# Attention: value product ahead of the probabilities' transpose, the feed-forward layers' parts placed anew, first weights loaded in halves

### Which function is being tuned?

```python
def xattn(x, context, ...):                      # x 16x64x512, context 16x512x512, float32
    Q, K, V = x @ Wq1, x @ Wk1, x @ Wv1          # self attention, padded and causal
    energy = jnp.where(pad | causal, NEG_INF, jnp.einsum('bqd,bkd->bqk', Q, K))
    z = softmax(energy / np.sqrt(32)) @ V
    x = layer_norm(x + z, ln1_g, ln1_b)
    Q, K, V = x @ Wq2, context @ Wk2, context @ Wv2
    energy = jnp.where(pad, NEG_INF, jnp.einsum('bqd,bkd->bqk', Q, K))
    z = softmax(energy / np.sqrt(32)) @ V
    x = layer_norm(x + z, ln2_g, ln2_b)
    z = relu(x @ fc1_w + fc1_b) @ fc2_w + fc2_b
    return layer_norm(x + z, ln3_g, ln3_b)

x = x + xattn(_layernorm(x), context, ...)
x = x + state_space(_layernorm(x), ...)
x = x + experts(_layernorm(x), ...)
```

### What was edited?

In the prologue the two weights of the first product are loaded in four transfers, the first two 128-row blocks of each and then the other two, and TensorE runs the four products over the first blocks, then over the others. The last weight product of the cross attention goes from before the first tile's probabilities' transpose to behind the product of probabilities and values (`attend`). In a step the transposes of xn and x2 change places, and so do their copies on ScalarE; the values come before the probabilities' transpose; the first feed-forward layer is split into two halves with the context transposes, the values and the probabilities' transpose between them; the second layer's four parts are placed as (0, 1), (2), (3) where they were (0), (1), (2, 3). ScalarE's ReLU goes behind the copy of the transposed probabilities.

```diff
     def sync(sp):
-        for a in range(2):
-            sp.dma_start(wqT[a], w_view(d[f"wq{a + 1}T"])).then_inc(s_w[f"w{a}"], 16)
-            sp.dma_start(wkT[a], w_view(d[f"wk{a + 1}T"])).then_inc(s_w[f"w{a}"], 16)
-            if a == 0:
-                sp.dma_start(xres[:], d["x"].rearrange("(t p) n -> p t n", p=P)).then_inc(s_x, 16)
+        for h, ks in (("w0", slice(0, 2)), ("w0_rest", slice(2, KD))):
+            sp.dma_start(wqT[0][:, ks, :], w_view(d["wq1T"])[:, ks, :]).then_inc(s_w[h], 16)
+            sp.dma_start(wkT[0][:, ks, :], w_view(d["wk1T"])[:, ks, :]).then_inc(s_w[h], 16)
+        sp.dma_start(xres[:], d["x"].rearrange("(t p) n -> p t n", p=P)).then_inc(s_x, 16)
+        sp.dma_start(wqT[1], w_view(d["wq2T"])).then_inc(s_w["w1"], 16)
+        sp.dma_start(wkT[1], w_view(d["wk2T"])).then_inc(s_w["w1"], 16)
...
     def tensor(pe):
-        pe.wait_ge(s_w["w0"], 32)
-        for m in range(KD):
-            weight_product(0, m)
+        for h, ks in (("w0", (0, 1)), ("w0_rest", (2, 3))):
+            pe.wait_ge(s_w[h], 32)
+            for m in range(KD):
+                weight_product(0, m, ks)
...
             keys_that_count(0, 0)
-            weight_product(1, 3)
             probabilities_transposed(0)
             attend(0)
+            weight_product(1, 3)
             x1_transposed(0, 0)
...
         def step(t, q, more):
             cross_energies(t, q)
+            if more:
+                xn_transposed(t + 1)
             if t > 0:
                 x2_transposed(t - 1)
-            if more:
-                xn_transposed(t + 1)
             keys_that_count(1, t)
...
             if t > 0:
-                hidden(t - 1)
+                hidden(t - 1, (0, 1))
             contexts_transposed(t)
             if more:
+                values(t + 1)
                 probabilities_transposed(t + 1)
-                values(t + 1)
+            if t > 0:
+                hidden(t - 1, (2, 3))
+            if more:
                 attend(t + 1)
             cross_values(t)
             if t > 0:
-                feed_forward(t - 1, (0,))
+                feed_forward(t - 1, (0, 1))
             if more:
                 x1_transposed(t + 1, 1 - q)
             if t > 0:
-                feed_forward(t - 1, (1,))
+                feed_forward(t - 1, (2,))
             if more:
                 cross_queries(t + 1)
             if t > 0:
-                feed_forward(t - 1, (2, 3))
+                feed_forward(t - 1, (3,))
...
     def scalar(act):
...
             softmax(0, 0)
+            probabilities(0)
             weight_product(1, 3)
-            probabilities(0)
...
         def step(t, q, more):
+            if more:
+                copy_of(s_tr, 2 * t + 3, tT, B_TR, s_tT)
             if t > 0:
                 copy_of(s_tr2, t, uT, B_F, s_uT)
-            if more:
-                copy_of(s_tr, 2 * t + 3, tT, B_TR, s_tT)
...
-            if t > 0:
-                relu(t - 1)
             copy_of(s_cT_mm, t + 1, cT, B_C, s_c)
             if more:
                 probabilities(t + 1)
+            if t > 0:
+                relu(t - 1)
+            if more:
                 copy_of(s_tr, 2 * t + 4, tT, B_TR, s_tT)
```

More of the change, by code:

```diff
@@ L174, in attention @@
     rinv = [sb(f"rinv{n}", [P, 1]) for n in range(2)]
-    s_w = {k: sem("A_" + k) for k in ("w0", "w1", "v1", "rest", "ln")}
+    s_w = {k: sem("A_" + k) for k in ("w0", "w0_rest", "w1", "v1", "rest", "ln")}
     s_dk = [sem(f"A_ctx_dk{q}") for q in range(2)]
@@ L312, in tensor, with weight_product @@
     def tensor(pe):
-        def weight_product(a, m):
-            for k in range(KD):
+        def weight_product(a, m, ks=range(KD)):
+            for k in ks:
                 mm = nc.tensor.matmul(ps[:, 4 * a + m, :], wqT[a][:, k, m * P:(m + 1) * P], wkT[a][:, k, :],
                                       start=(k == 0), stop=(k == KD - 1))
-            mm.then_inc(s_wqk_mm, 1)
-        pe.wait_ge(s_w["w0"], 32)
-        for m in range(KD):
-            weight_product(0, m)
+            if KD - 1 in ks:
+                mm.then_inc(s_wqk_mm, 1)
+        for h, ks in (("w0", (0, 1)), ("w0_rest", (2, 3))):
+            pe.wait_ge(s_w[h], 32)
+            for m in range(KD):
+                weight_product(0, m, ks)
         pe.wait_ge(s_const, n_const[0])
@@ L329, in transposes, with widths_out @@
             mm.then_inc(s, 1)
-        def widths_out(bank, w, src, s):
-            for m in range(KD):
+        def widths_out(bank, w, src, s, ms=range(KD)):
+            for m in ms:
                 for k in range(KD):
@@ L336, in widths_out @@
                                           start=(k == 0), stop=(k == KD - 1))
-            mm.then_inc(s, 1)
+            if KD - 1 in ms:
+                mm.then_inc(s, 1)
         def xn_transposed(t):
@@ L423, in x2_transposed, with hidden @@
             transposes(B_F, x2, s_tr2)
-        def hidden(t):
+        def hidden(t, ms=range(KD)):
             pe.wait_ge(s_uT, t + 1)
-            widths_out(B_F, fc1, uT, s_f1_mm)
+            widths_out(B_F, fc1, uT, s_f1_mm, ms)
         def feed_forward(t, ks):
```

### What did one profiled run look like?

One profiled execution on the slowest core, in us unless ns is written; L12 is line 12 of the kernel. 1 busy time (PEld: TensorE's weight loads), 2 busy tenths in 40 slices (PEclk: granted clock), 3 DMA queues, 4 the chain that ended last, 5 costly groups with the idle time before them and its releaser, 6 DMA issues. The chain is left out here.

```text
span 1562.4 us, 20783 instructions
## 1 busy us (share of the span) xinstructions
PE 1466.5 (94%) x8080; PEld 1100.3 (70%) x8080; DVE 714.6 (46%) x1454; ACT 380.8 (24%) x788; POOL 295.3 (19%) x408
## 2 busy tenths in 40 slices
PE   7889999999688899999999898999999999999998
PEld 3555565586576778787777577767787787878776
DVE  0234444449988868666865633731121212112124
ACT  1121111154645344343433111000111111111110
POOL 1011111113352333323241301240000000000003
PEclk9999999999798999999999899999999999999999
DMA  9542226400100021222123227855675857667535
GB/s 368 217 162 108 108 108 246 172 1 1 41 8 1 24 74 52 68 61 68 41 68 114 69 68 280 304 192 178 247 288 207 295 210 285 248 248 286 211 146 162
DMA packets 129837, 235.72 MB, mean 151 GB/s; under 512 B 8170, under 2 KB 40938, under 8 KB 125156
## 3 DMA queue, kind: packets, MB, share of 16 engines
q1 hardware_dynamic: 121796, 214.21, 38.5%
q0 software_dynamic: 4864, 15.21, 2.8%
q10 hardware_dynamic: 3104, 5.31, 0.9%
HBM read 217.34 MB, written 18.94 MB: 151 GB/s over the span
## 5 line engine op out<-in xcount | busy, mean ns | idle before, releaser
L2225 PEld LDWEIGHTS psC<-C_hTs,C_w 128*128 128x128 f32 x1536 | 209.3, 190 | 6.7 <-issue 6.7
L2225 PE MATMUL psC<-C_hTs,C_w 128*128 128x160 f32 x1536 | 212.1, 300 | 0.0
L2431 DVE TENSOR_TENSOR C_hTs<-C_sl,psC 128x160 f32<-128x160 f32 x128 | 41.1, 321 | 208.7 <-ACT C_sl L2301 208.7
L2233 PE MATMUL psC<-C_w,C_hTs 128*128 128x512 f32 x256 | 114.1, 598 | 0.9 <-DVE C_hTs L2431 0.8
L1081 PE MATMUL psAB<-arena,w_in_a 128*128 128x128 f32 x768 | 108.8, 278 | 5.0 <-ACT arena L1322 5.0
L2154 POOL DMA_INDIRECT C_gathered<-expert_rows,C_slot_i x16 | 16.7, 1046 | 477.5 <-DMA expert_rows<-C_gathered 472.9
L2301 ACT ACTIVATE C_sl<-psC 128x160 f32<-128x160 f32 x128 | 38.9, 304 | 266.0 <-PE psC L2225 193.3
L1081 PEld LDWEIGHTS psAB<-arena,w_in_a 128*128 128x128 f32 x768 | 97.7, 194 | 8.3 <-ACT arena L1402 5.1
L335 PEld LDWEIGHTS psAB<-arena 128*128 128x128 f32 x768 | 89.7, 195 | 15.4 <-ACT arena L512 8.9
L335 PE MATMUL psAB<-arena 128*128 128x128 f32 x768 | 93.7, 281 | 5.0 <-ACT arena L512 4.8
L2233 PEld LDWEIGHTS psC<-C_w,C_hTs 128*128 128x128 f32 x256 | 47.3, 190 | 55.6 <-issue 54.6
(11 more groups left out here) (275 smaller groups left out, 2488.9 us busy)
## 6 DMA issues: line engine op xcount, KB each, us to landing
C_w<-in_ew SPq DMA_DIRECT2D x48, 1024.0 KB, 9.5
C_w<-in_ew SPq DMA_DIRECT2D x16, 2048.0 KB, 10.8
arena<-in_sw SPq DMA_DIRECT2D x96, 256.0 KB, 3.4
arena<-in_ctxT SPq DMA_DIRECT2D x16, 1024.0 KB, 6.9
arena<-in_ctx SPq DMA_DIRECT2D x16, 1024.0 KB, 7.0
w_in_a<-in_ew SPq DMA_DIRECT2D x16, 1024.0 KB, 7.3
C_w<-in_sw SPq DMA_DIRECT2D x8, 1024.0 KB, 16.5
C_w<-in_sw SPq DMA_DIRECT2D x3, 2048.0 KB, 13.7
```

Of the source, the lines that this page charges most:

```text
L2225: mm = nc.tensor.matmul(ps[:, 2 + m % 3, a * CAP:(a + 1) * CAP], w_of(q, a, k, m), xsT[q][:, k, :], start=(k == 0), stop=(k == KD - 1))
L2233: mm = nc.tensor.matmul(ps[:, 5 + q, :], eT[q][:, m, 0:P], w2[q][:, m, :], start=(m == 0), stop=(m == MH - 1))
L2431: nc.vector.tensor_tensor(eT[q][:, m, :], sl[m % 2][:, 0:CAP], ps[:, 2 + m % 3, CAP:2 * CAP], ALU.mult).then_inc(s_e, 1)
```

### How fast was the old version?

| what | value |
|---|---|
| time, three runs | 1566.44 us median, 1564.43 to 1566.47 us |
| profiled execution, its own time | 1564.27 us |
| span of that execution in the trace | 1562.4 us |
| TensorE matmul busy | 1466.5 us, 94% |
| VectorE busy | 714.6 us, 46% |
| ScalarE busy | 380.8 us, 24% |
| mean granted TensorE clock | 0.969 of full |

### What was expected?

TensorE's single program order was taken to set attention's time, so the gain is waits removed: start 2.7, prologue 3.5, six steps 9, step 0 about 0.1, sum about 15 us, nearly all kept, giving 1551.5 us (1546 to 1559).

### Faster or slower?

New time over old: 0.9881, so faster.

| | before | after |
|---|---|---|
| time, median of 4 runs | 1565.55 us | 1547.88 us (1547.25 to 1548.76) |
| profiled execution, its own time | 1564.27 us | 1548.76 us |
| span in the trace | 1562.4 us | 1546.9 us |

The medians differ by 17.7 us. The ratio of the times is put at 0.9881, with a 95% interval from 0.9865 to 0.9897, which is between 16.1 and 21.1 us less. The direction and the range (1546 to 1559 us) held; the time is 3.6 us under the one forecast.

What follows compares the result with a forecast made beforehand.

Steps and rivals of the forecast that it cites:

- The steps, forecast at 9 us: Six later attention steps: each loses waits of 0.57 us before the queries and 0.95 us before probabilities times values; 9 us.
- The prologue, forecast at 3.5 us: First tile's end: weight product fills the later gap, about 1.6 us, and matmuls behind speed up, some 2.4 us; counted 3.5.
- the danger: First tile's end: the 2 us wait before the probabilities' transpose halves TensorE's speed for the product behind it, 3.7 us more.
- The start, forecast at 2.7 us: Launch: with half of the weights needed, TensorE begins about 2.7 us earlier; second halves come while it works on the first.
- The rest was kept: After attention: the state-space stage starts when attention lets go of its engines, so nearly all of about 15 us is kept.
- The way to slower: Attention: slower product behind the new wait, weight halves landing together, each step's waits back; about 1570 us, chance of slower 0.02.

### Why was the prediction right?

**The main cause.** The attention stage goes at the pace of one sequence of work on TensorE (busy for 231.5 of the 246.3 us from the first tile's cross energies to the last tile's before, and for 230.2 of 236.4 us after), and the change put independent work where TensorE had waited for VectorE and ScalarE. The last tile's cross energies, the last place before the state-space stage joins in, start at 293.06 us instead of 309.27 us, 16.2 us earlier. Of that, 10.1 us come from six steps that are 34.13 us long instead of 35.81 us, 3.5 us from the end of the prologue and 2.5 us from the earlier start. With the new order of the steps alone, and start and prologue as before, the steps gave the same 10.1 us and the kernel took 1554.68 us, where the kernel before took 1566.51 us on the same chip. The shares of start and prologue are read from traces; the two were run only together.

**Which part of the steps' order does it.** Most is the split of the first feed-forward layer. Its second half, 1.95 us, stands between the values and the product that needs them and covers VectorE's copy of the values. With the layer put back whole and the rest of the change kept, TensorE waited 0.84 us there again and a step took 35.20 us: 1.07 us of the 1.68 us. Another 0.49 us goes with the change of places of the xn and x2 transposes, and of their copies on ScalarE, which took away a wait of 0.57 us before the queries; that is read from the two traces. It was not run by itself, and neither was the new place of ScalarE's ReLU. The order that gives the change its name, the values ahead of the probabilities' transpose, is worth 0.12 us in step 0 alone once the layer is split: with the transpose first again a step took 34.14 us, the same. The new places of the second layer's parts are worth nothing that shows: with the old ones a step took 34.15 us.

**The steps, forecast at 9 us, were the term mis-sized most (10.1 us).** The forecast added up the idle times in front of two products, 0.57 and 0.95 us. Counted from start to start, the stretch with the product of probabilities and values became 1.19 us shorter and that before the queries 0.49 us, 1.68 us in all. The 0.95 us of idle time stand for 1.11 us: the row of the values in front of it says 3.60 us, but where nothing waits the next row starts 3.44 us after it. The rest is the product itself, which shows longer after a wait (1.10 us, against 1.02 us without one). The Trainium skill, "Perfetto Trace Analysis", section "Tensor Engine Instruction (MATMUL, LD_WEIGHTS)", says that the end of a TensorE instruction in a trace is worked out from its size and a delay, and not observed. The trace agrees in that gaps read from such ends (1.52 us a step) and the starts (1.68 us) do not give the same; the starts decide.

**The prologue, forecast at 3.5 us, gave 3.52 us, and that it fits so well is partly luck.** The mechanism held: the last weight product, moved behind the product of probabilities and values, filled the 4.14 us wait for the normed x1; the new wait for the softmax was put at about 2 us and measured 1.89 us; and the queries behind ran in 3.81 us instead of 5.89 us. But the sizes differ. The forecast reckoned 1.6 us from the waits and 2.4 us from faster matmuls, and counted 3.5 of these 4.0 us without giving a reason. Measured, the waits became 2.6 us shorter (4.14 and 0.73 us before, 1.89 and 0.35 us after), and the x1 transposes and queries took 2.5 us less, start to start. Behind the new wait, however, the next two products took 1.78 and 4.68 us where they had taken 1.12 and 3.68 us, 1.7 us more, at a mean granted clock of 0.76 in the 7 us around them. This was named as the danger (3.7 us for the weight product); it came, at 1.0 us for that product and 0.7 us for the smaller one.

**The start, forecast at 2.7 us, gave 2.51 us in the two traces.** With half of each weight waited for, TensorE began 3.16 us earlier, at 6.00 us, more than the 2.7 us reckoned from 5.5 us per 2 MB. Its first 32 instructions then took 0.66 us longer than before, since they ran at half pace, 0.86 us apart, for longer. No row shows a wait for the second halves. The length of that slow beginning differs between executions: with the same start the 32 instructions took 15.49 to 16.73 us in four kernels, and the whole start is worth 2.3 to 3.8 us, depending on the pair of traces. So 2.7 us lies within what was measured, and the second digit means little.

**The rest was kept.** That nearly all would be handed on held: from the last tile's cross energies to the end it was 1253.1 us before and 1253.8 us after.

**The 3.6 us between the forecast 1551.5 us and 1547.88 us** have three parts. The forecast started from 1566.44 us, the median of three runs of the kernel before; over four runs it is 1565.55 us, 0.9 us less. Attention gave 16.2 us where 15 had been added up, 1.2 us more, nearly all of it in the steps. The other 1.5 us (17.7 us between the medians, less 16.2) come from no place that the traces show: the two profiled executions differ by 15.5 us, and the same program behind attention took 1253.1 to 1257.8 us in six kernels. The interval of the ratio (16.1 to 21.1 us) just holds the 16.2 us of attention; how much of the 1.5 us would stay over more runs is open.

**The way to slower did not come about.** It had three conditions: the slower clock behind the new wait came, at less than half of its price; the halves of the weights landing together did not, since TensorE began at 6.00 us and never waited for the second ones; and the lone last part of the second layer nearly covers the copy behind it, so that the cross energies start 0.95 us after that part starts, where the part by itself takes 0.86 us. With the old places of these parts the step was no shorter.

### What carries over to other kernels?

Where one engine's program order sets the time and each wait is for a copy on another engine of less than a microsecond, look for independent work of the same engine that can be cut into pieces longer than the copy, and put one piece into each gap. Here a piece of 1.95 us covered a copy of 0.69 us, and this one split of a layer was worth 6.4 us, while the order of the values and the transpose beside it was worth 0.1 us. Count such a gain from start to start of the work on both sides, not from the idle column. And compare traces at a landmark at the end of the stage that was changed: here the same program behind it differed by up to 4.7 us between kernels, more than the start (2.5 us) or the prologue (3.5 us) gave.

### What did the runs show of the hardware that was not expected?

- A wait of 1.89 us and a short one of 0.35 us, with one transpose of 0.33 us between them, were followed by matmuls at a mean granted clock of 0.76 over 7 us, that is partly at the lower level of 1.2 GHz; a product that takes 3.60 us elsewhere took 4.68 us. It repeated: in the three other kernels with this prologue the product took 4.05, 4.93 and 5.05 us behind the same waits. In the steps, with waits of 0.57 and 0.95 us before the change, the granted clock stayed at 1.00.
- At the launch the first products stand twice as far apart, 0.86 us instead of 0.43 us, while the granted clock reads 1.00. The weight loads in front of them, after the change, where the first product starts at 6.00 us:

```profile
9.57 0.34 PEld L317 LDWEIGHTS psAB<-arena 128*128 128x128 f32 x1 [0.52 <-issue]
10.43 0.34 PEld L317 LDWEIGHTS psAB<-arena 128*128 128x128 f32 x1 [0.52 <-issue]
11.05 0.19 PEld L317 LDWEIGHTS psAB<-arena 128*128 128x128 f32 x1 [0.29 <-issue]
11.48 0.19 PEld L317 LDWEIGHTS psAB<-arena 128*128 128x128 f32 x1 [0.24 <-issue]
```

  The slow part ended 5.1 us behind the first product here, 3.5 us behind it in the kernel before, and 3.3 us behind it in another kernel with the new start: it does not go with the start's code alone.
- Over the same 100 us of the same code in the state-space stage the granted clock was 0.89, 0.85 and 0.81 in three kernels, which took 1253.1, 1253.8 and 1257.8 us from the last tile's cross energies to the end. Why it falls more in one than in another is not shown.
